# The causal mask of the second scores: sixteen small bf16 matmuls a batch in place of four selects

**Profiler page.** One profiled execution on the slowest core, in us unless ns is written; L12 is line 12 of the kernel. 1 busy time (PEld: TensorE's weight loads), 2 busy tenths in 40 slices (PEclk: granted clock), 3 DMA queues, 4 the chain that ended last, 5 costly groups with the idle time before them and its releaser, 6 DMA issues.

```text
span 880.9 us, 21662 instructions
## 1 busy us (share of the span) xinstructions
PE 765.8 (87%) x6977; PEld 518.2 (59%) x6977; DVE 652.1 (74%) x1774; ACT 637.6 (72%) x1185; POOL 539.4 (61%) x634
## 2 busy tenths in 40 slices
PE   5798899887998889988785847999999999968994
PEld 2344555544554445544454636888888888867773
DVE  5766778788785887847654637778777877757897
ACT  3489889867786877866586836988888888859630
POOL 6476666878886788866566653056656566544531
PEclk9899999989998999988899868999999999989998
DMA  4552544432221222211102123667777788773983
GB/s 123 168 187 74 170 130 132 142 123 64 75 80 57 69 81 61 80 45 46 33 8 71 39 71 111 248 219 246 261 235 261 257 285 304 252 258 112 245 238 106
DMA packets 100934, 126.97 MB, mean 144 GB/s; under 512 B 20919, under 2 KB 82039, under 8 KB 94807
## 3 DMA queue, kind: packets, MB, share of 16 engines
q1 hardware_dynamic: 92183, 107.08, 38.3%
q0 software_dynamic: 8640, 18.50, 6.0%
HBM read 77.84 MB, written 39.64 MB: 133 GB/s over the span
## 4 chain that ended last, share of the span: by engine, by line
PE 55%; issue 13%; DVE 11%; ACT 9%; POOL 8%; SPq 1%; another core or an unknown queue 1%; DVEq 0%; DMA 0%; ACTq 0%; POOLq 0%
PE bank L1373 5%; PE bank L1385 5%; PE bank L1450 4%; PE bank L1448 4%; PE bank L1459 4%; PE bank L1449 4%; PE bank L1461 4%; PE bank L1460 4%; ACT prob L781 3%; POOL y_scratch L1234 3%; PE bank L1353 3%; PE bank L1369 2%; POOL prob L1212 2%; DVE nm L853 2%; PE bank L1328 2%
## 5 line engine op out<-in xcount | busy, mean ns | idle before, releaser
L781 ACT ACTIVATE prob<-bank,padb,sc 120x512 f32<-120x512 f32 x256 | 178.3, 776 | 73.5 <-PE bank L1373 62.5
L1234 POOL DMA_INDIRECT y_scratch<-yo,ti x142 | 141.2, 994 | 127.3 <-DVE yo L1135 95.4
L1212 POOL TENSOR_SCALAR_AFFINE_SELECT prob<-prob 120x512 f32<-120x512 f32 x256 | 160.8, 636 | 87.4 <-ACT prob L781 81.7
L853 DVE TENSOR_REDUCE nm<-bank 128x4 f32<-128x480 f32 x256 | 150.4, 648 | 59.7 <-PE bank L1353 59.5
L1112 DVE TENSOR_TENSOR gl<-gf,gh 128x512 fp32r<-128x512 f32 (+1 forms) x220 | 143.5, 655 | 61.4 <-ACT gh L829 55.1
L1227 POOL DMA_INDIRECT xs_scratch<-x2r,idx x128 | 127.5, 996 | 47.7 <-issue 32.9
L829 ACT ACTIVATE gh<-gf 128x512 fp32r<-128x512 f32 (+1 forms) x220 | 132.5, 602 | 5.1
L823 ACT ACTIVATE gf<-bank,wt 128x512 f32<-128x512 f32 (+1 forms) x156 | 99.9, 641 | 7.1 <-remote 4.6
L823 ACT ACTIVATE gf<-bank,shb 128x512 f32<-128x512 f32 x64 | 43.5, 680 | 45.9 <-PE bank L1450 20.2
L1373 PE MATMUL bank<-qblk,kT 32*120 32x512 f32 x512 | 75.1, 632 | 0.0
L1385 PE MATMUL bank<-prob,vm 120*32 120x128 f32 x2048 | 70.9, 278 | 3.7 <-ACT vm L750 1.6
(11 more groups left out here) (202 smaller groups left out, 1681.2 us busy)
## 6 DMA issues: line engine op xcount, KB each, us to landing
wt<-w_scratch SPq DMA_DIRECT2D x39, 1032.0 KB
xt<-xs_scratch SPq DMA_DIRECT2D x32, 280.0 KB
w_scratch<-x2t SPq DMA_DIRECT2D x8, 1024.0 KB, 5.2
wt<-y_scratch SPq DMA_DIRECT2D x28, 256.0 KB, 5.0
xs_scratch<-padc SPq DMA_DIRECT2D x15, 280.0 KB, 2.7
x<-in_x SPq DMA_DIRECT2D x16, 256.0 KB, 3.0
qblk<-qT SPq DMA_DIRECT2D x64, 64.0 KB
x_scratch<-x SPq DMA_DIRECT2D x16, 256.0 KB, 2.4
```

The costliest lines, as they stand in the source:

```text
L781: e.activation(prob[u % NP][0:LK, :], banks[bi][0:LK, :], ACT.Exp, scale=sc[0:LK, 0:1], bias=padb[0:LK, t:t + 1]).then_inc(a_ex, 1)
L853: e.tensor_reduce(nm[:, g, i // 2, :], bk[:, 0:480].rearrange("p (j k) -> p j k", j=4), AX.X, ALU.max, negate=True).then_inc(v_mx, 1)
L1212: e.affine_select(out=pv, in_=pv, compare_op=ALU.is_ge, fill=0.0, base=0, pattern=[[0, 4], [1, 128]], channel_multiplier=-1).then_inc(p_cu ...
L1234: e.indirect_dma_start(y_dram, bass.IndirectOffsetOnAxis(ap=ti_[r % NWS][:, c:c + 1], axis=0), yo_[r % NYO][:, c, :], None).then_inc(d_y[r ...
```

**Old kernel.**

| | before |
|---|---|
| time, median of 3 (lowest to highest) | 878.77 us (877.49 to 882.35) |
| the profiled execution, time and span | 882.6 us, 880.9 us |
| PE busy | 765.8 us, 87% |
| DVE busy | 652.1 us, 74% |
| ACT busy | 637.6 us, 72% |
| POOL busy | 539.4 us, 61% |
| granted clock of TensorE, mean | 0.95 |

**Computes.**

```python
scores = einsum('bhqd,bhkd->bhqk', Qh, Kh) / sqrt(d_head)          # 64 x 16 x 128 x 120
causal = arange(Lk)[None, :] > arange(Lq)[:, None]
scores = where(causal, -inf, scores)
scores = where(key_padding_mask[:, None, None, :], -inf, scores)
probs = where(all(isinf(scores)), 1.0 / Lk, softmax(scores, axis=-1))
x = x + einsum('bhqk,bhkd->bhqd', probs, Vh).reshape(B, Lq, 128) @ wo.T + bo
# then: layer norm, sigmoid router, top 2 of 8 experts, gelu experts, shared expert, row scaling, + x
```

**Change tried.** The four selects of a batch on POOL go away, and "PV" waits for the exponentials instead. "B" now begins in each of its four banks with four bf16 matmuls of 32 rows by 128 columns, which write a large negative number where the key lies behind the query; they stand ahead of the wait for the turned maximum, and the matmul with the maximum accumulates on them. Their constants come by one more DMA (245 KB) at the start and are turned into bf16 by two copies on DVE. An ACT operation of one column in "oTs", whose result the next one took as its bias, goes away too, with one small operation on DVE at the start.

```diff
+    one[:, :, 32:64] = np.eye(32)
+    query = 32 * np.arange(4)[None, :, None] + np.arange(32)[:, None, None]
+    d = np.zeros((4, 32, 4, LK), np.float32)
+    d[:] = np.where(np.arange(LK) > query, -BIG, 0.0)
...
+            e.dma_start(prob[2][:, 0:4 * LK], causalT).then_inc(d_cau, 16)
...
                     e.wait_ge(m_tO, t + 1)
-                    e.wait_ge(a_oT, t)
-                    e.activation(oc[:, :], bk[:, 127:128], ACT.Identity, scale=pt_[:, 0:1]).then_inc(a_oc, 1)
-                    e.wait_ge(a_oc, t + 1)
                     e.wait_ge(m_wo, max(t - 1, 0))
-                    e.activation(oT_[t % 2][:, :], bk[:, 0:128], ACT.Identity, scale=pt_[:, 1:2], bias=oc[:, 0:1]).then_inc(a_oT, 1)
+                    e.activation(oT_[t % 2][:, :], bk[:, 0:128], ACT.Copy).then_inc(a_oT, 1)
...
                 elif stage == "masks":
-                    e.wait_ge(d_cau, 32)
+                    e.wait_ge(d_cau, 48)
...
+                    e.tensor_copy(causk[:, :, :], prob[2][:, 0:4 * LK].rearrange("p (c k) -> p c k", c=4)).then_inc(v_msk, 1)
+                    e.tensor_copy(eyeb[:, :], prob[1][:, 32:64]).then_inc(v_msk, 1)
...
-                elif stage == "B":
-                    for g in range(4):
-                        u = 4 * t + g
-                        pv = prob[u % NP][0:LK, :].rearrange("p (j q) -> p j q", j=4)
-                        e.wait_ge(a_ex, u + 1)
-                        e.affine_select(out=pv, in_=pv, compare_op=ALU.is_ge, fill=0.0, base=0, pattern=[[0, 4], [1, 128]],
-                                        channel_multiplier=-1).then_inc(p_cut, 1)
...
                 elif stage == "B":
                     e.wait_ge(d_qb[n % 2], 64 * (n // 2 + 1))
                     e.wait_ge(a_K, n + 1)
+                    if t == 0:
+                        e.wait_ge(v_msk, 5)
+                    taken = bank_of[stage, n, i]
+                    for c in range(4):
+                        for g, (b, had) in enumerate(taken):
+                            if c == 0:
+                                emptied(had)
+                            e.matmul(banks[b][0:LK, :].rearrange("p (j q) -> p j q", j=4)[:, :, 32 * c:32 * c + 32],
+                                     causk[32 * g:32 * g + 32, c, :],
+                                     eyeb[32 * g:32 * g + 32, :].unsqueeze(1).to_broadcast([32, 4, 32]),
+                                     start=(c == 0), stop=False, skip_group_check=True)
                     e.wait_ge(v_nT, n + 1)
-                    taken = bank_of[stage, n, i]
-                    for g, (b, had) in enumerate(taken):
-                        emptied(had)
+                    for g, (b, _) in enumerate(taken):
                         e.matmul(banks[b][0:LK, :], selb[32 * g:32 * g + 32, i, :],
-                                 nmT_[n % 2][32 * g:32 * g + 32, :, :].rearrange("p j q -> p (j q)"), start=True, stop=False,
+                                 nmT_[n % 2][32 * g:32 * g + 32, :, :].rearrange("p j q -> p (j q)"), start=False, stop=False,
                                  skip_group_check=True)
...
                     e.wait_ge(a_V, n + 1)
-                    e.wait_ge(p_cut, 4 * t + 4)
+                    e.wait_ge(a_ex, 4 * t + 4)
```

More of the change, by code:

```diff
@@ L132, in mask_constants @@
     c[:, KB] = 1.0
-    one = np.zeros((4, 32, 32), np.float32)
+    one = np.zeros((4, 32, 64), np.float32)
     one[:, 0:KB, 0:KB] = np.eye(KB)
-    return c.reshape(128, 512), one.reshape(128, 32)
+    one[:, :, 32:64] = np.eye(32)
+    query = 32 * np.arange(4)[None, :, None] + np.arange(32)[:, None, None]
+    d = np.zeros((4, 32, 4, LK), np.float32)
+    d[:] = np.where(np.arange(LK) > query, -BIG, 0.0)
+    return c.reshape(128, 512), one.reshape(128, 64), d.reshape(128, 4 * LK)
 def stage_order():
@@ L328, in xattn_moe_kernel @@
 def xattn_moe_kernel(nc, x, ctxT, mask, maskT, wqT, wkT, wvT, woT, bqT, bkT, bvT, bo, gate_w, gbias,
-                     up_w, down_w, wtail, sw_up, sb_upT, sw_down, sb_downT, consts, causal, unit, out):
+                     up_w, down_w, wtail, sw_up, sb_upT, sw_down, sb_downT, consts, causal, unit, causalT, out):
     m_dram = nc.dram_tensor("m_scratch", (NB, LK), BF16, kind="Internal").ap()
@@ L358, in xattn_moe_kernel @@
         causb = sb("causb", [128, 4, 128], BF16)
+        causk = sb("causk", [128, 4, LK], BF16)
+        eyeb = sb("eyeb", [128, 32], BF16)
         mrow_ = [sb(f"mrow{i}", [128, GB, 4, KB], BF16) for i in range(2)]
@@ L401, in xattn_moe_kernel @@
         on_ = [sb(f"on{i}", [128, 4, 4, 8]) for i in range(2)]
-        oc = sb("oc", [128, 1])
         oT_ = [sb(f"oT{i}", [128, 128]) for i in range(2)]
@@ L522, in xattn_moe_kernel @@
         d_out, d_out0 = sem("d_out"), sem("d_out0")
-        p_set, p_vz, p_kb, p_qb, p_rs1, p_rs2, p_xb, p_cut, p_wl, p_fs = map(
-            sem, ("p_set", "p_vz", "p_kb", "p_qb", "p_rs1", "p_rs2", "p_xb", "p_cut", "p_wl", "p_fs"))
+        p_set, p_vz, p_kb, p_qb, p_rs1, p_rs2, p_xb, p_wl, p_fs = map(
+            sem, ("p_set", "p_vz", "p_kb", "p_qb", "p_rs1", "p_rs2", "p_xb", "p_wl", "p_fs"))
         v_set, v_msk, v_id, v_bob, v_km, v_vis, v_poi = map(sem, ("v_set", "v_msk", "v_id", "v_bob", "v_km", "v_vis", "v_poi"))
@@ L534, in xattn_moe_kernel @@
             sem, ("v_xl", "v_id2", "v_wm", "v_ws", "v_lo", "v_ye", "v_yo", "v_fin"))
-        a_id, a_xh1, a_xT, a_K, a_Q, a_V, a_ex, a_U, a_oc, a_oT, a_xh2, a_x2T, a_er, a_wh, a_xh, a_ge, a_hi = map(
-            sem, ("a_id", "a_xh1", "a_xT", "a_K", "a_Q", "a_V", "a_ex", "a_U", "a_oc", "a_oT", "a_xh2", "a_x2T", "a_er", "a_wh", "a_xh", "a_ge", "a_hi"))
+        a_id, a_xh1, a_xT, a_K, a_Q, a_V, a_ex, a_U, a_oT, a_xh2, a_x2T, a_er, a_wh, a_xh, a_ge, a_hi = map(
+            sem, ("a_id", "a_xh1", "a_xT", "a_K", "a_Q", "a_V", "a_ex", "a_U", "a_oT", "a_xh2", "a_x2T", "a_er", "a_wh", "a_xh", "a_ge", "a_hi"))
         m_vis, m_bo, m_xT, m_K, m_Q, m_V, m_A, m_nT, m_B, m_PV, m_tz, m_tO, m_wo, m_x2T, m_rt, m_rk = map(
@@ L572, in _ @@
             e.dma_start(prob[0][:, :], causal).then_inc(d_cau, 16)
-            e.dma_start(prob[1][:, 0:32], unit).then_inc(d_cau, 16)
+            e.dma_start(prob[1][:, 0:64], unit).then_inc(d_cau, 16)
+            e.dma_start(prob[2][:, 0:4 * LK], causalT).then_inc(d_cau, 16)
             e.wait_ge(v_km, 1)
@@ L777, in _ @@
                         if u == 0:
-                            e.wait_ge(v_poi, 8)
+                            e.wait_ge(v_poi, 7)
                         if u >= NP:
@@ L881, in _ @@
                     e.wait_ge(v_poi, 3)
-                    e.tensor_scalar(pt_[:, 0:1], pt_[:, 1:2], -1.0, 1.0, ALU.mult, ALU.add).then_inc(v_poi, 1)
                     e.tensor_scalar(sc[:, :], pt_[:, 1:2], SCALE, None, ALU.mult).then_inc(v_poi, 1)
                     e.tensor_scalar(poison, pz[:, :], pt_[:, 1:2], 10.0, ALU.mult, ALU.mult).then_inc(v_poi, 1)
-                    e.wait_ge(v_poi, 6)
+                    e.wait_ge(v_poi, 5)
                     e.tensor_tensor(pz[:, :], poison, poison, ALU.subtract).then_inc(v_poi, 1)
@@ L1183, in _ @@
                     if q == 0:
-                        e.wait_ge(v_msk, 3)
+                        e.wait_ge(v_msk, 5)
                         e.wait_ge(v_id, 2)
                     else:
-                        e.wait_ge(v_poi, 8)
+                        e.wait_ge(v_poi, 7)
                         e.memset(kblk_[1][:, :, :, :], 0.0).then_inc(p_kb, 1)
@@ L1525 @@
         "unit": mask_constants()[1],
+        "causalT": mask_constants()[2],
     }
```

**Estimate beforehand.** PE was taken to set attention's pace, busy 87 to 90 of every 100 us. Terms 30.5 - 5 - 2 - 4 - 3 - 2 + 1 = 15.5 us, taken as 12, gave 891 us, range 875 to 904.

**Outcome.** The edit cost 1.6% of the run time.

The changed kernel takes 892.47 us (median of 10, 890.51 to 897.46) against 879.69 us for the kernel before (median of 10): a ratio of 1.0159, 95% interval 1.0126 to 1.0192, so it is slower by 1.6%, clear of the noise. The profiled execution took 891.17 us. Ratios here are estimated over fast runs alone and can differ by up to 0.3% from the quotient of the medians given beside them.

What follows compares the result with a forecast made beforehand.

Steps and rivals of the forecast that it cites:

- What leaves GpSimd was hidden, since TensorE never waits for it: Attention: the selects' POOL work, 37.8 us in one 100 us stretch, was hidden, as no long PE wait is for POOL.
- the masks fill 5 us of it: Last "B" of a group: new matmuls use waits for turned maxima, 0.48 us each over eleven waits, about 5 us.
- The new matmuls cost 30.5 us, of which about 7 fall into idle time: Second-score masks on PE: 0.48 us a batch, 30.5 us for 64; 5 us fill maximum waits, 2 other waits.
- The shorter oT step gives 4 us: ACT's step to oT in attention: shortening it takes some 4 us of PE's 10.8 us of waits for it.
- The larger constants cost 1 us at the start: Kernel start: the larger constants add 1 us.
- what the selects held back: Last batches: exponential straight to "PV" saves perhaps 3 us; second layer norm's POOL operations no longer queue behind selects, 2 us.
- strongest way to the other side: PE's idle time in attention: selects lengthen it, new matmuls fit inside; about 870 us; chance 0.22 for faster by over 0.5%.

**Why the time came out inside the range, for reasons that the prediction had only in part.**

The prediction was slower, 891 us within 875 to 904, and 892.47 us was measured. The direction was forecast, but the near match is luck: the prediction left out the largest loss, that of the scatters, and put too low what the change gives back and too high what its matmuls cost.

**The main cause of the slower time was not foreseen.** The selects did one thing besides masking: GpSimd waited for ScalarE's exponentials ahead of them, and so issued its scatters (indirect DMAs of rows to the experts) in pairs, with 2.6 us of selects between. Without them it runs ahead and issues, beside pairs, trains of four to eight, 1.27 us apart, and during a train in attention TensorE pauses inside runs of matmuls that wait for no semaphore. With a bare wait for the exponentials put back on GpSimd, and nothing else, the changed kernel ran at 0.9721 of the kernel before instead of 1.0159, and the pauses went from 17.4 to 0.6 us. With three short memsets between scatters instead of that wait it ran at 0.974 with no pause. So the trains cost 4.4 points, some 39 us of 880; the medians, 892.47 and 863.68 us, are 29 us apart, but of two lots in which the kernel before differs by 7 us. With the mask matmuls left out in both, and in one lot, it is 26.3 us (876.70 against 850.42). Without the trains the change is a gain of 2.8%.

**"What leaves GpSimd was hidden, since TensorE never waits for it" was wrong.** With the selects put back in the changed kernel the ratio was 0.9956, without them and kept in step 0.9721: they cost some 21 us (18.7 by the medians). The prediction gave 5 us to this. One way is through VectorE. The kernel before, VectorE's small operations from 40 to 480 us:

```profile
L946 DVE SCALAR_TENSOR_TENSOR nb<-mv,rstd 128x4 f32<-128x4 f32 x15 | 15.7, 1046 | 7.9 <-POOL rstd L1218 7.9
...
L908 DVE TENSOR_TENSOR nm<-nm 128x64 bf16<-128x64 f32 x15 | 6.8, 453 | 0.5
```

and the changed kernel:

```profile
L913 DVE TENSOR_TENSOR nm<-nm 128x64 bf16<-128x64 f32 x15 | 3.6, 238 | 0.5
...
L951 DVE SCALAR_TENSOR_TENSOR nb<-mv,rstd 128x4 f32<-128x4 f32 x15 | 3.4, 225 | 1.2 <-POOL rstd L1216 1.2
```

and the changed kernel with the selects put back:

```profile
L951 DVE SCALAR_TENSOR_TENSOR nb<-mv,rstd 128x4 f32<-128x4 f32 x15 | 4.9, 324 | 6.5 <-POOL rstd L1223 6.5
L913 DVE TENSOR_TENSOR nm<-nm 128x64 bf16<-128x64 f32 x15 | 4.6, 305 | 0.5
```

An operation on four numbers a partition took 1,046 ns in the kernel before and 225 ns in the changed one, and the one that finishes the maxima 453 and 238 ns, while the reduction from PSUM kept its 648 and 650 ns. The means hide two kinds: in the kernel before, the first takes 152 to 164 ns in the six places where GpSimd does nothing beside it, and 549 to 2,362 ns in the nine where it meets GpSimd's work; each of the nine ends 17 to 19 ns after one of GpSimd's instructions, most often a select. With the selects put back the mean is only 324 ns, since only three of 15 meet GpSimd's work, 593 to 1,218 ns each. All of VectorE's work in that kernel is 646.4 us, near the 652.1 of the kernel before and not the 614.0 of the changed one. The Trainium skill, in "SBUF — State Buffer", section "Who interferes with whom", says that a VectorE instruction with two SBUF inputs contends with a GpSimd instruction that reads SBUF, as an exclusive lock, and that tensor_reduce doesn't. The trace agrees: the operation with both inputs in SBUF is held until a select ends, for up to 2,362 ns, and the reduction isn't. TensorE's wait for the turned maximum, 19.4 us from 40 to 480 us in the kernel before (13.5 put down to VectorE and 5.9 to no releaser), is 0.7 us in the changed one, where the prediction had the masks fill 5 us of it. Not all of that is relief, since some pauses lie just ahead of it; with the selects put back, though, waits for maxima of 11.8 and 5.3 us return. How the 21 us divide between VectorE's relief and the shorter way from the exponential to PV was not tried.

**"The new matmuls cost 30.5 us, of which about 7 fall into idle time" had the right row and the wrong net size.** Their row shows 34.5 us in the changed kernel. But with GpSimd kept in step the kernel with them took 863.68 us and without them 850.42 us: 13.3 us net, not 23.5. The two groups of matmuls behind them in the same banks became 15.8 us shorter (95.6 against 111.4 us). Beside the selects the net is smaller still: the kernel before with the shorter oT step was at 0.990, the same with masks as well at 0.9956, 5 us apart with intervals that overlap.

**"The shorter oT step gives 4 us" was right in kind and undersized**: alone in the kernel before it gave a ratio of 0.990 (0.9827 to 0.9973), some 9 us. The prediction bounded it by the waits that the profile named for it, 10.8 us, and took part; the interval reaches from 2 to 15 us. ScalarE also got 47.2 - 18.3, some 29 us, of its own time back.

**"The larger constants cost 1 us at the start"** can't be told from nothing: the first matmul of PV starts at 43.4 us in place of 43.1, and between 42.5 and 44.3 us in other kernels with the same constants.

Put together from the ratios, in us of 880: -9 (oT), +5 (masks beside selects), -21 (selects gone), +39 (trains), in all +14, which is the ratio of 1.0159. Each step starts at the ratio where the one before ends, so that they add up is no check of them; each stands on its own two runs, to within some 4 to 7 us. The prediction had +23.5 for the masks net of what they fill, -4 for oT, -5 for what the selects held back, +1 for the start, and nothing for the trains. Its strongest way to the other side was that the selects lengthen the idle time by making other work late, so that the kernel ends near 870 us. That is near what happens as soon as the trains are broken up (863.68 and 857.27 us, beside 886.82 and 881.29 for the kernel before).

**What to carry to other kernels.**

Work that is taken off an engine may have been its brake: before removing it, ask what the engine will issue earlier and closer together, DMAs above all, and if need be keep the wait and drop only the work. An engine for which nobody waits by name can still cost time, through the operations that grow longer while it runs: compare one short instruction's mean with its shortest. And price added matmuls by a run with and without them, as those behind them in the same bank may get shorter.

**What was not expected of the hardware.**

While scatters of GpSimd follow one another every 1.27 us, TensorE runs its instructions as if they reached it slowly: it starts a few, pauses, and starts a few more, 32 weight loads and 32 matmuls in 7.3 us instead of 0.81. At 1.8 us from one to the next nothing was seen. Beside pairs 1.27 to 1.5 us apart it is rarer: in the changed kernel five of the 16 pairs up to 440 us have a pause of 0.3 to 0.5 us, and in the kernel kept in step none of 39. The changed kernel, 384 to 392 us, within the longest train (length, PE, PEld, DVE, ACT, POOL busy, PE clock, DMA share, GB/s), and the 16 us ahead of it:

```profile
384.00:392.00 8.00, 3.10 (x22) 1.09 (x19) 0.00 (x0) 2.99 (x4) 4.79 (x5) 0.81 0.18 62
366.00:382.00 16.00, 15.17 (x240) 9.58 (x239) 11.85 (x42) 11.15 (x23) 8.77 (x9) 1.00 0.26 77
```

TensorE starts 41 instructions in these 8 us, some 5 a us. That is an estimate of what reaches it during a train, and it would explain why trains behind attention, where it starts some 7 a us with waits between them, bring no pauses; no run tried it. The DMA engines are at 0.18 of their time, less than ahead of it, so their load isn't the reason. Nor is it a page of instructions on its way: the DMA queues of the same 8 us carried

```profile
q0 software_dynamic: 192, 0.43, 15.6%
q1 hardware_dynamic: 144, 0.07, 2.7%
```

and no packet of an instruction queue; over all 36 pauses, 31 have none in flight. The Trainium skill, in "Runtime: NRT & Kernel Launch", section "Instruction fetch mechanics", says that a sequencer fetches blocks of 16 KiB through its own DMA queue while it runs the current one, and that this is mostly hidden. The trace agrees: the changed kernel has from 100 to 400 us

```profile
q8 instruction: 33, 0.54, 0.8%
```

which is 16 KB and about 1.1 us a packet, and the kernel with spaced scatters has 50 such packets from 40 to 480 us and not one pause. What the scatters take from TensorE's sequencer stays open. The granted clock is 0.81 of full speed in the stretch of the pauses, which has 1.2 GHz for a part of it and 2.4 GHz for the rest, and it was 1.00 ahead of them; in the kernel with spaced scatters it is 1.00 from 100 to 400 us. Against the kernel before this is no second loss: that one has 0.97 in each of its three stretches there, without the pauses.
